# Ten more products on a constant tile in TensorE's waits ahead of block 0's first gate

**Profile.** One profiled execution on the slowest core, in us unless ns is written; L12 is line 12 of the kernel. 1 busy time (PEld: TensorE's weight loads), 2 busy tenths in 40 slices (PEclk: granted clock), 3 DMA queues, 4 the chain that ended last, 5 costly groups with the idle time before them and its releaser, 6 DMA issues.

```text
span 176.3 us, 3222 instructions
## 1 busy us (share of the span) xinstructions
PE 164.5 (93%) x1072; PEld 110.2 (62%) x1072; DVE 115.5 (66%) x308; ACT 118.9 (67%) x253; POOL 93.6 (53%) x217
## 2 busy tenths in 40 slices
PE   7988699998988999999999999999999998999990
PEld 3876497786834685568656765677547643854570
DVE  2667989757974977398639954995579534853340
ACT  3357696987988766985788588859787078416510
POOL 2100438864379566556775485557557855605630
PEclk9999699999999999999999999999999999999999
DMA  6999999920020061206120604051403220740002
GB/s 171 301 343 335 406 411 410 412 93 0 0 89 0 4 121 44 105 4 119 30 119 6 119 4 145 6 100 21 149 0 75 48 119 0 80 146 16 0 23 99
DMA packets 21200, 20.59 MB, mean 117 GB/s; under 512 B 16064, under 2 KB 17088, under 8 KB 21184
## 3 DMA queue, kind: packets, MB, share of 16 engines
q1 hardware_dynamic: 21184, 20.39, 37.3%
HBM read 12.39 MB, written 4.19 MB: 94 GB/s over the span
## 4 chain that ended last, share of the span: by engine, by line
PE 28%; ACT 27%; DVE 26%; issue 11%; POOL 4%; DVEq 0%; ACTq 0%
PE out_ps L968 8%; DVE h L708 7%; PE gate_ps L954 6%; ACT silu L355 6%; PE up_ps L954 6%; ACT hhi L361 5%; DVE xs L670 5%; DVE y_sb L720 5%; ACT probs L308 4%; ACT xn L336 4%; ACT L308 4%; DVE scores L612 3%; ACT row_hi L345 2%; PE att_ps L981 2%; DVE stats L567 2%
## 5 line engine op out<-in xcount | busy, mean ns | idle before, releaser
L480 POOL TENSOR_TENSOR hlo<-h,hhi 128x512 f16<-128x512 f32 (+1 forms) x54 | 59.7, 1109 | 48.0 <-ACT hhi L361 48.0
L708 DVE SCALAR_TENSOR_TENSOR h<-up_ps,silu 128x512 f32<-128x512 f32 (+1 forms) x54 | 33.8, 626 | 32.2 <-ACT silu L355 31.9
L361 ACT CAST hhi<-h 128x512 f16<-128x512 f32 (+1 forms) x54 | 30.7, 568 | 23.0 <-DVE h L708 23.0
L968 PE MATMUL out_ps<-wd_T,hhi 128*128 128x256 f16 x180 | 40.3, 273 | 0.3 <-POOL hlo L480 0.3
L968 PE MATMUL out_ps<-wd_T,hlo 128*128 128x256 f16 x180 | 40.3, 273 | 0.0
L355 ACT ACTIVATE silu<-gate_ps 128x512 f32<-128x512 f32 (+1 forms) x54 | 29.2, 544 | 15.5 <-PE up_ps L954 15.5
L954 PE MATMUL gate_ps<-xhi,wg_T 128*128 128x512 f16 (+1 forms) x108 | 30.1, 360 | 2.9 <-DVE h L708 2.6
L954 PE MATMUL up_ps<-xhi,wu_T 128*128 128x512 f16 (+1 forms) x108 | 30.1, 361 | 0.0
L954 PE MATMUL gate_ps<-xlo,wg_T 128*128 128x512 f16 (+1 forms) x108 | 29.8, 356 | 0.0
L954 PE MATMUL up_ps<-xlo,wu_T 128*128 128x512 f16 (+1 forms) x108 | 29.6, 355 | 0.0
L968 PEld LDWEIGHTS out_ps<-wd_T,hhi 128*128 128x128 f16 x180 | 17.6, 98 | 4.2 <-POOL hlo L480 1.1
(11 more groups left out here) (138 smaller groups left out, 218.7 us busy)
## 6 DMA issues: line engine op xcount, KB each, us to landing
xs<-in_x SPq DMA_DIRECT2D x7, 512.0 KB, 11.8
xT<-in_x_T SPq DMA_DIRECT2D x7, 512.0 KB, 12.6
out_y<-y_sb SPq DMA_DIRECT2D x6, 512.0 KB, 2.6
wg_int<-in_w_gate SPq DMA_DIRECT2D x1, 768.0 KB, 16.8
wu_int<-in_w_up SPq DMA_DIRECT2D x1, 768.0 KB, 17.2
wd_int<-in_w_down SPq DMA_DIRECT2D x1, 768.0 KB, 17.9
xs<-in_x SPq DMA_DIRECT2D x2, 256.0 KB, 3.9
xT<-in_x_T SPq DMA_DIRECT2D x2, 256.0 KB, 5.3
```

The lines of the kernel that those rows point to most:

```text
L361: nc.scalar.copy(hhi[:, c, 0:n], h32[:, c, 0:n]).then_inc(hhi_ready, 1)
L480: nc.gpsimd.tensor_tensor(hlo[:, c, 0:n], h32[:, c, 0:n], hhi[:, c, 0:n], ALU.subtract).then_inc(hlo_ready, 1)
L708: v.scalar_tensor_tensor(out=h32[:, c, 0:n], in0=up_ps[c % 2][:, 0:n], scalar=H_SCALE / (LN_SCALE * QUANT), in1=silu[:, c % 2, 0:n], op0=A ...
L968: last = mm(y_bank(k, j)[:, y_cols(k, j)], half[:, c, j * P:(j + 1) * P], wd_T[:, c], start=(c == 0 and n == 0 and first), stop=(c == HC - ...
```

**Timings so far.**

- median of 3 runs: 178.41 us (178.14 to 178.67)
- the profiled execution: 178.13 us, its span 176.3 us
- TensorE matmul busy: 164.5 us (93%)
- ScalarE busy: 118.9 us (67%)
- VectorE busy: 115.5 us (66%)
- GpSimd busy: 93.6 us (53%)
- mean granted TensorE clock: 0.989 of full speed
- granted clock from 17.6 to 19 us, 19 to 22 us, 22 to 23 us: 0.89, 0.50, 0.95

**Reference program.**

```python
def _L0_xattn_ref(ix, iother, W, b):
    ex, eother = ix @ W.T + b, iother @ W.T + b
    align = softmax(einsum('bld,bmd->blm', ex, eother), axis=-1)
    return einsum('blm,bmd->bld', align, iother)

def _L0_ffn_ref(x, w_gate, w_up, w_down):      # int32 weights, scaled by 1/127
    gate, up = einsum('bsd,hd->bsh', x, wg), einsum('bsd,hd->bsh', x, wu)
    return einsum('bsh,dh->bsd', silu(gate) * up, wd)

x = x + tanh(g_xattn[0]) * _L0_xattn_ref(layernorm(x), ctx_1024, W, b)
x = x + tanh(g_ffn[0]) * _L0_ffn_ref(layernorm(x), w_gate, w_up, w_down)
```

**Change tried.** Three calls of `keep_warm` are added, 2 + 2 + 6 products. They write `up_ps[0]`, the bank out of which the keys were copied before and into which `gate_up(0, 0)` writes next. No wait is added or taken away.

```diff
             pe.wait_ge(key_copied, DC)
             score(0)
             score(1, gate_ps[0])
+            keep_warm(2, up_ps[0])
             pe.wait_ge(ident_set, 2)
             transpose_probs(0)
             pe.wait_ge(bdot_copied, 1)
             score(2, out_ps[0], (0,))
+            keep_warm(2, up_ps[0])
             pe.wait_ge(ctxm_in[0], 16)
 
             pe.wait_ge(s_added, 1)
...
             transpose_probs(1)
             score(2, out_ps[0], (1, 2, 3))
             attend(1, (out_ps[1],))
+            keep_warm(6, up_ps[0])
             pe.wait_ge(x1_ready, 1)
             t2(0)
```

**Outcome.** The kernel needs nearly the same time, 0.47% less.

With the change the kernel takes 178.17 us (median of 20 runs, 176.91 to 178.66), beside it the kernel before 178.78 us (20 runs, 177.89 to 179.80): ratio 0.9953, 95% interval 0.9932 to 0.9973. It is faster by about half a per cent. The profiled execution took 177.55 us, its span is 175.8 us (before: 178.13 and 176.3).

A forecast was written before the change was run, and what follows sets the result against it. Not TensorE but VectorE's row maximum, then ScalarE's exponentials and table load, were taken to hold the first silu. TensorE's 1.3 us ahead counts nothing; 0 to 0.2 us lost, perhaps 0.17 us won: 178.4 us, range 177.7 to 178.9.

The forecast's parts named there:

- likeliest case: Whole kernel: the time stays within 0.3% of the kernel before, chance 0.70.
- within 0.3%: Whole kernel: the change moves the time by no more than 0.3% either way, chance 0.70.
- faster: Whole kernel: the time falls, to 177.1 us if TensorE's 1.3 us ahead come through whole; chance 0.17.
- TensorE's lead: Block 0, first pairs and transposes: TensorE runs some 1.3 us ahead, all waited away before the down products.
- the second pair: Ahead of block 0's attention: needs 0.44 us in an idle of 0.22 us, delaying the first attention product 0.1 to 0.2 us.
- faster would need the lead to come through whole: Whole kernel: a gain requires TensorE's 1.3 us ahead in block 0 to survive entirely, giving 177.1 us.
- VectorE's wait for the first silu: Block 0, where VectorE waits for silu: perhaps 0.17 us won.
- one trace's dip: Near block 0's transposes: granted clock reads 0.50 after TensorE idles 1.63 us; six products of 1.3 us should keep it up.

**Why the prediction was right in its number and wrong in its likeliest case.**

**The time.** 178.4 us was forecast, 177.7 to 178.9; 178.17 us was measured, inside the range. But "within 0.3%" had been given 0.70 and "faster" 0.17, and the change made the kernel 0.47% faster. The price of the gain was not in the sum at all, and that the number fitted is in part luck: "no change" was put at the 178.41 us of three runs of the kernel before, whose median over 20 runs is 178.78.

**Right: TensorE's lead is waited away.** The forecast was that the products hold the clock, that TensorE then runs over a microsecond ahead, and that the first silu does not move, since ScalarE's exponentials and its table load come ahead of it. The clock went from 0.50 to 1.00, the transposes from 1.08 to 0.67 us, a pair of the block's first up products from 0.63 to 0.38 us, and TensorE was 1.05 us ahead at the end of the block's first low half; the silu starts 4.24 us after the transposes before and after. From the first attention product to the last output tile the traced executions took 158.11 us before and 158.28 us after. With the six products ahead of the transposes alone, at a held clock, that stretch was 158.12 us; the eight of its twelve runs that held the clock took 178.62 us on average, beside 178.86 for the kernel before.

**Right: the second pair costs.** The two products ahead of block 0's attention were priced at 0.1 to 0.2 us on the first attention product. From the start of the copy of the scaled probabilities to the first sum of the attention on VectorE it was 1.39 us before (12.79 to 14.18) and 1.55 us after (13.01 to 14.56): 0.16 us.

**Wrong: the step "faster would need the lead to come through whole".** Beyond 0.17 us in VectorE's wait for the first silu, which stayed (0.17 and 0.16 us), the forecast gave a gain no other way than through TensorE's lead. The gain needs no lead. In both traces of the change it lies behind the last output tile: the last store is issued 1.08 and 1.05 us after that tile starts, where it was 2.19 us before. Before, the issue of the third of the last four stores took 2.01 us, because a fetch of instructions of 1.48 us began beside it, 0.30 us after that tile started; with the change the fetch began 1.1 us earlier against the tile, ahead of the stores, and the longest issue was 0.89 us. That this fetch is TensorE's, and what it costs, is shown by the kernel before with one wait added at TensorE's end: the fetch moved behind the stores, all four were issued in 0.45 us or less each, and the time fell to 0.9914 (0.9885 to 0.9942) of the kernel before. Twenty products of a single column, with the clock falling as before, moved the fetch ahead of the stores and gave 0.9909. So the main cause of the gain that the traces show is the place of an instruction fetch at the end of the program, 150 us behind the products that were added: 1.1 us of the end, and nothing of the stretch before it. How often the change's other runs have the fetch there is not shown; both traced ones are among its faster runs.

The Trainium skill, page "Runtime: NRT & Kernel Launch", section "Instruction fetch mechanics", says that an engine's instructions are refilled in blocks of 16 KiB by DMA, that the cost of crossing from one block to the next is "mostly hidden", and that a taken branch out of the loaded pages forces a fetch. The trace agrees with the size (0.02 MB a packet, nine of them, 0.15 MB in all). With the branch it agrees in part: in the kernel before and in four others the fetch begins 0.74 to 0.76 us after TensorE's branch over the code for wide weights has ended, but in both traces of the change it begins 0.15 and 0.13 us ahead of that branch, so there it was not the branch that called for it. Of a cost to another engine the section says nothing, and that is where this fetch was paid: in the 2.01 us issue of a store on SyncE.

**Missed: the low clock is not always 3.4 us long.** The forecast took one trace's dip, absorbed whole, for all. In the profiled execution of the kernel before with that wait at TensorE's end the clock was low for about 10 us and the stretch to the last output tile took 159.61 us, 1.5 us more. Of the 60 runs of the kernel before beside the later runs, 18 had a mean clock below 0.98, as that execution (0.967) did; they took 179.16 us on average, the other 42 took 178.66. The change, with a clock of 0.996 or more in all its 32 runs, has no such runs. This makes a second, smaller part of the gain likely, by these means some 0.15 us (18 of 60 times 0.5 us, an estimate). With the wait at TensorE's end in both kernels, the change was worth 0.9879 against 0.9914, intervals overlapping, so this part is argued and not shown. The six products ahead of the transposes alone were not always enough: in four of twelve runs the mean clock was 0.98, and these took 180.13 us.

**What stays open.** How the 0.47% divides between the two parts; and what decides where the fetch falls. It does not creep with the number of instructions ahead of it. With nothing added, with the six products alone, with ten products of one column, and with the change less twenty waits, it began 0.29 to 0.30 us after the last output tile started; with the change it began 0.84 and 0.80 us ahead of that start, with twenty products of one or of 256 columns about 3.4 us ahead. Ten products of one column add as many instructions as the change and left the fetch on the third store (2.37 us, ratio 0.9992). The change's first 20 runs reach from 176.91 to 178.66 us, and with the wait at TensorE's end it took 0.9879; so in some of its runs the stores seem still to wait long, which no trace caught. The change with twenty waits left out took 0.9964 although its traced execution had a 2.25 us issue; four of its twelve runs were about 1 us faster than the other eight, so the fetch may fall differently from run to run, which is not shown.

**What to carry to other kernels.**

When an edit early in an engine's list changes the time, compare the two traces stage by stage from a common event on, and look at the last few microseconds before believing a reason near the edit: here everything between the first attention product and the last output tile took the same time within 0.2 us (158.11 and 158.28 us). Look there for "instruction" packets beside the last stores; one wait for the last output tile ahead of the engine's end was worth about twice the filler products (0.9914 against 0.9953). A dip of the clock in one trace is one draw: note the mean clock of all runs before pricing it.

**What the runs showed of the hardware that was not expected.**

- A 16 KB fetch for one engine can stretch the DMA issue of another. The third store's issue took 2.37, 2.25, 2.01 and 1.68 us beside fetches of 1.85, 1.71, 1.48 and 1.35 us, the second store's 0.89 and 0.86 us in the two traces of the change; none took more than 0.45 us in the four kernels where the fetch fell elsewhere. Five of these six issues ended 0.36 us after the fetch did, whatever its length, the sixth (1.68 us) 0.16 us after it. Not every issue beside a fetch is stretched: the first store's, in the two traces of the change, lay within one and took 0.33 us, and twelve transposing moves that had part of one beside them took their usual time within 0.03 us. Four moves were stretched, in the kernel before one to 2.30 us, where the same move took 1.33 us after the change, without a fetch beside it:

```profile
151.57 2.30 SPq L269 DMA_TRANSPOSE xlo<-row_lo  x1
```

```profile
152.11 1.33 SPq L269 DMA_TRANSPOSE xlo<-row_lo  x1
```

- Inserting forty instructions of nearly no work (twenty products of one column) made the kernel 0.9% faster.
- In the traces the place of TensorE's last fetch goes with its last branch: where the fetch came 0.74 to 0.76 us behind that branch (five kernels), the branch instruction took 0.37 us; where it came ahead of the branch (both traces of the change, both kernels with twenty products), 0.24 to 0.25 us. The change with the wait at TensorE's end lies between: 0.25 us, and the fetch 0.59 us behind the branch. Why the fetch comes early in one kernel and late in another is not shown.
- The start of single executions differs by more than the whole effect: the first attention product started at 12.92 us in one and at 14.23 us in another, although neither kernel changes anything ahead of it. A difference of 0.5 us between two single spans says little here; the same stage in both says more.
